# Graph steps: the ratio-and-step search, exponentials first, and the unit diagonal added once in the opening

**Trace summary.** One profiled execution on the slowest core, in us unless ns is written; L12 is line 12 of the kernel. 1 busy time (PEld: TensorE's weight loads), 2 busy tenths in 40 slices (PEclk: granted clock), 3 DMA queues, 4 the chain that ended last, 5 costly groups with the idle time before them and its releaser, 6 DMA issues. The chain is left out here.

```text
span 2681.4 us, 23242 instructions
## 1 busy us (share of the span) xinstructions
PE 2493.2 (93%) x7936; PEld 1099.1 (41%) x7936; DVE 2146.4 (80%) x2433; ACT 1564.2 (58%) x2523; POOL 415.7 (16%) x276
## 2 busy tenths in 40 slices
...
GB/s 247 159 38 126 63 31 38 49 32 30 38 10 30 95 136 81 74 76 92 76 91 52 32 133 32 106 94 95 93 96 87 102 79 62 32 17 49 88 11 85
DMA packets 140845, 198.06 MB, mean 74 GB/s; under 512 B 14440, under 2 KB 88104, under 8 KB 135344
## 3 DMA queue, kind: packets, MB, share of 16 engines
...
## 5 line engine op out<-in xcount | busy, mean ns | idle before, releaser
L659 DVE SCALAR_TENSOR_TENSOR g_junk<-g_prob,g_next_trial 128x2048 uint8<-128x2048 f32 x462 | 1094.3, 2369 | 15.5
L795 ACT ACTIVATE g_junk_act<-g_prob,g_neg_trial 128x2048 uint8<-128x2048 f32 x176 | 352.0, 2000 | 3.4
L791 ACT ACTIVATE g_junk_act<-g_prob,g_neg_trial 128x2048 uint8<-128x2048 f32 x176 | 352.1, 2001 | 2.1
L600 POOL TENSOR_SCALAR g_met_trial<-g_next_trial 128x4 f32<-128x4 f32 (+1 forms) x126 | 157.3, 1249 | 996.3 <-DVE g_next_trial L665 737.9
L1039 PE MATMUL g_psum<-g_B,g_late_room 128*128 128x512 f32 x512 | 233.5, 602 | 15.3 <-ACT g_late_room L712 10.4
L2164 PE MATMUL e_acc<-e_prob,Wh 128*64 128x512 f32 x1024 | 231.0, 601 | 12.7 <-DVE e_prob L2133 12.7
L2133 DVE SCALAR_TENSOR_TENSOR e_prob<-e_source,reach,edge 128x2048 f32<-128x2048 f32 (+1 forms) x128 | 225.0, 1811 | 20.7 <-PE e_acc L2164 11.1
L601 POOL TENSOR_SCALAR g_next_trial<-g_next_trial 128x4 f32<-128x4 f32 (+1 forms) x126 | 228.4, 1813 | 9.0
L991 PE MATMUL g_psum<-room,g_adj_T 128*128 128x512 f32 x512 | 222.9, 592 | 7.4 <-DMA g_adj_T<-in_adj_t_dram 7.4
L1499 PE MATMUL t_psO<-V,t_PT 128*128 128x512 f32 x512 | 228.0, 593 | 0.8 <-ACT t_PT L1390 0.8
L1480 PE MATMUL t_psL<-hT,Wh 128*128 128x512 f32 x512 | 222.5, 592 | 3.8 <-DVE room L1344 2.4
...
## 6 DMA issues: line engine op xcount, KB each, us to landing
...
```

The lines of the kernel that those rows point to most:

```text
L600: nc.gpsimd.tensor_scalar(met_trial[:, k % 2, 0:w], next_trial[:, k % 2, 0:w], hi, None, ALU.mult).then_inc(choices_set, 1)
L659: chain(nc.vector.scalar_tensor_tensor(out=junk[:, :], in0=row, scalar=at[:, m:m + 1], in1=row, op0=ALU.is_ge, op1=ALU.mult, accum_out=mas ...
L791: chain(nc.scalar.activation(junk_act[:, :], row, ACT.Sign, bias=neg_trial[:, :], accum_out=balance[:, :]))
L795: chain(nc.scalar.activation(junk_act[:, :], row, ACT.Relu, bias=neg_trial[:, :], accum_out=excess[:, :]))
```

**Old kernel.**

| what | before |
|---|---|
| time, median of 3 runs | 2688.05 us (2686.79 to 2696.35) |
| time of the profiled execution | 2683.22 us |
| its span | 2681.4 us |
| TensorE (PE) busy | 2493.2 us, 93% |
| VectorE (DVE) busy | 2146.4 us, 80% |
| ScalarE (ACT) busy | 1564.2 us, 58% |
| GpSimd (POOL) busy | 415.7 us, 16% |
| first trial passes of VectorE's paired search, L659 | 462 x 2369 ns |
| ScalarE's sign and relu passes, L791 and L795 | 176 x 2001 ns and 176 x 2000 ns |

**Computes.**

```python
def _L0_gnn_ref(X, S, W1, W2, W3, U1_0, U1_1, U2_0, U2_1, gamma, beta):   # S is adj
    S = S + jnp.eye(n)
    R = S / jnp.clip(S.sum(axis=1, keepdims=True), 1e-12)
    Z, Xf, Xa = 0, X, X
    for s in range(2):
        A = _adj_from_feats(Xa, W1, W2, W3)
        Xf = R @ Xf
        Xa = A @ Xa
        Z = Z + (Xf @ U1s[s] + Xa @ U2s[s])
    return layernorm(X + Z) * gamma + beta

def _adj_from_feats(Xa, W1, W2, W3):
    logits = (Xa @ W1) @ W2 @ (Xa @ W3).T
    # per row: softmax; keep the largest entries until their sum reaches 0.9;
    # softmax again over those kept
    ...
h = jnp.maximum(_layernorm(x), 0.0)
x = x + _L0_gnn_ref(h, adj, ...)
```

**Change tried.**

1. The unit diagonal. Before, `rel` began with the identity times the tile's own rows and a matmul with `diag` (the identity times the row's degree, made by ScalarE per tile) times a stored row. Now the 16 diagonal blocks of adj are loaded in the opening, GpSimd adds the identity to them, and they are stored to `self_dram`; the stream of adj takes one part in eight from there. One matmul and the ScalarE item `dg` go; the stored rows (`Be`, `uye`) are scaled by the degree when they leave PSUM. The weights U1 are loaded after that store.
2. The search. From round 8 on, the trial of the searches that stand alone (ScalarE's, and tile 15 on VectorE) moves by a step of fixed size, added or taken away, in place of a ratio.
3. The order. The exponentials of the first tiles of each step stand ahead of ScalarE's search. ScalarE takes 6 rounds of tile 15 in step 0 (none before) and 7 in step 1 (8 before); VectorE has 15 (21) and 14 (13).
4. The opening. The relu of the layer norm is taken by ScalarE when it copies the transposed rows, and by VectorE later for the rows themselves. The four query pieces have room each (`q_stage`), and the reciprocal of the degrees is made in two parts.

```diff
+            for i in range(NT):
+                sp.dma_start(self_parts[:, i, :, :], io["adj_t"][i, :, i // PART * PART:(i // PART + 1) * PART, :]).then_inc(self_in, 16)
             for i in range(AHEAD):
                 sp.dma_start(degree_row(i), io["adj"][i * P:(i + 1) * P, :]).then_inc(row_first[i], 16)
...
-            for n in range(2):
-                sp.dma_start(U[:, n, :, :], io[f"l0_u1_{n}"].rearrange("(k p) a -> p k a", p=P)).then_inc(u_in, 16)
...
+                    if rest[0] == i // PART:
+                        part = self_dram[i].rearrange("p (j n) -> p j n", j=PART)
...
+                elif what == "selfout":
+                    sp.wait_ge(self_raised, PART)
+                    sp.dma_start(self_dram.rearrange("i p n -> p i n"), self_parts.rearrange("p i j n -> p i (j n)"))\
+                        .then_inc(self_out, 16)
+                elif what == "u1":
+                    sp.wait_ge(self_out, 16)
+                    for n in range(2):
+                        sp.dma_start(U[:, n, :, :], io[f"l0_u1_{n}"].rearrange("(k p) a -> p k a", p=P)).then_inc(u_in, 16)
...
-q0out:0.0 q0out:0.1 q:0.0 q:0.1 q0out:0.2 adj:0.0.0 q0out:0.3 adj:0.0.1 q:0.2 q:0.3 adj:0.0.2 adj:0.0.3 adj:0.0.4 row:0.5
+q0out:0.0 selfout:0.0 q0out:0.1 u1:0.0 q:0.0 q:0.1 q0out:0.2 adj:0.0.0 q0out:0.3 adj:0.0.1 q:0.2 q:0.3 adj:0.0.2 adj:0.0.3 adj:0.0.4 row:0.5
...
-deg:0.3 deg:0.4 exp:0.0 deg:0.5 exp:0.1 S:0.0 R:0.0 exp:0.2 deg:0.6 exp:0.3 deg:0.7 S:0.0 R:0.0 exp:0.4 exp:0.5 deg:0.8 deg:0.9
+deg:0.3 deg:0.4 exp:0.0 exp:0.1 exp:0.2 deg:0.5 exp:0.3 deg:0.6 exp:0.4 deg:0.7 exp:0.5 deg:0.8 S:0.0 Be:1.0 R:0.0 Be:0.0
...
+            pool.wait_ge(id_made, 2)
+            pool.wait_ge(self_in, 16 * NT)
+            for j in range(PART):
+                blocks = self_parts[:, j::PART, j, :]
+                nc.gpsimd.tensor_tensor(blocks, blocks, ident[:, :].unsqueeze(1).broadcast_to([P, NT // PART, P]), ALU.add).then_inc(self_raised, 1)
...
+                    if k >= FINE_FROM:
+                        chain(nc.scalar.activation(neg_trial[:, :], reached[:, :], ACT.Identity, scale=step, bias=neg_trial[:, :]))
+                        continue
                     chain(nc.scalar.activation(factor[:, :], reached[:, :], ACT.Identity, scale=spread[:, k:k + 1],
                                                bias=middle[:, k:k + 1]))
...
-                    nc.tensor.matmul(bank, ident[:, :], rows[:, i, :], start=True, stop=False)
                     m = loads["f" if s else "c", s, i]
                     pe.wait_ge(in_loaded[m % 2], 16 * (m // 2 + 1))
-                    pe.wait_ge(diag_made, related[s, i] + 1)
-                    nc.tensor.matmul(bank, diag[:, :], row_in[:, m % 2, :], start=False, stop=False).then_inc(diag_used, 1)
+                    nc.tensor.matmul(bank, ident[:, :], row_in[:, m % 2, :], start=True, stop=False)
```

More of the change, by code:

```diff
@@ L18 @@
 BISECT_STEPS = 21
+DEGREE_PART = 8
+FINE_FROM = 8
 class Chain:
@@ L118 @@
 B:1.5 B:0.5 B:1.6 B:0.6 B:1.7 B:0.7 B:1.8 B:0.8 B:1.9 B:0.9 B:1.10 B:0.10 B:1.11 B:0.11 B:1.12 B:0.12 B:1.13 B:0.13 B:1.14
[L119 to L122, removed]
@@ L123 @@
-mm:0.3.1 tr:0.3.3 mm:0.3.2 tr:0.4.0 scores:0.12 mm:0.3.3 tr:0.4.1 turn:0.3 mm:0.4.0 kq:0.3 tr:0.4.2 mm:0.4.1 tr:0.4.3 mm:0.4.2
-scores:0.13 mm:0.4.3 tr:0.5.0 tr:0.5.1 turn:0.4 uy:0.3 kq:0.4 ue:0.3 uy:0.4 ue:0.4 mm:0.5.0 scores:0.14 tr:0.5.2 rel:0.8
-mm:0.5.1 tr:0.5.3 mm:0.5.2 mm:0.5.3 turn:0.5 rel:0.9 kq:0.5 uy:0.5 ue:0.5 tr:0.6.0 tr:0.6.1 mm:0.6.0 tr:0.6.2 mm:0.6.1 tr:0.6.3
+B:0.14 B:1.15 B:0.15 rel:0.0 scores:0.6 rel:0.1 scores:0.7 rel:0.2 rel:0.3 scores:0.8 tr:0.0.0 tr:0.0.1 rel:0.4 mm:0.0.0
@@ new lines @@
+scores:0.9 tr:0.0.2 rel:0.5 mm:0.0.1 tr:0.0.3 mm:0.0.2 mm:0.0.3 tr:0.1.0 tr:0.1.1 turn:0.0 mm:0.1.0 kq:0.0 tr:0.1.2 mm:0.1.1
+tr:0.1.3 mm:0.1.2 tr:0.2.0 mm:0.1.3 tr:0.2.1 turn:0.1 uy:0.0 kq:0.1 ue:0.0 uy:0.1 scores:0.10 ue:0.1 mm:0.2.0 tr:0.2.2 rel:0.6
+scores:0.11 mm:0.2.1 tr:0.2.3 mm:0.2.2 mm:0.2.3 tr:0.3.0 tr:0.3.1 turn:0.2 mm:0.3.0 kq:0.2 tr:0.3.2 mm:0.3.1 tr:0.3.3 mm:0.3.2
+mm:0.3.3 tr:0.4.0 tr:0.4.1 turn:0.3 uy:0.2 kq:0.3 ue:0.2 uy:0.3 scores:0.12 ue:0.3 mm:0.4.0 tr:0.4.2 rel:0.7 scores:0.13
@@ L126 @@
+mm:0.4.1 tr:0.4.3 mm:0.4.2 mm:0.4.3 tr:0.5.0 tr:0.5.1 turn:0.4 mm:0.5.0 scores:0.14 kq:0.4 tr:0.5.2 mm:0.5.1 tr:0.5.3 mm:0.5.2
+mm:0.5.3 turn:0.5 uy:0.4 kq:0.5 ue:0.4 uy:0.5 ue:0.5 rel:0.8 rel:0.9 tr:0.6.0 tr:0.6.1 mm:0.6.0 tr:0.6.2 mm:0.6.1 tr:0.6.3
 mm:0.6.2 mm:0.6.3 tr:0.7.0 tr:0.7.1 mm:0.7.0 turn:0.6 tr:0.7.2 mm:0.7.1 kq:0.6 tr:0.7.3 mm:0.7.2 mm:0.7.3 tr:0.8.0 tr:0.8.1
-uy:0.6 turn:0.7 ue:0.6 kq:0.7 uy:0.7 ue:0.7 mm:0.8.0 tr:0.8.2 mm:0.8.1 tr:0.8.3 mm:0.8.2 tr:0.9.0 mm:0.8.3 tr:0.9.1 mm:0.9.0
@@ L128 @@
-tr:0.9.2 turn:0.8 mm:0.9.1 kq:0.8 tr:0.9.3 mm:0.9.2 mm:0.9.3 tr:0.10.0 tr:0.10.1 xw:0.0 xw:0.1 mm:0.10.0 turn:0.9 tr:0.10.2
-uy:0.8 mm:0.10.1 tr:0.10.3 xw:0.2 mm:0.10.2 xw:0.3 scores:0.15 mm:0.10.3 turn:0.10 kq:0.9 ue:0.8 uy:0.9 kq:0.10 ue:0.9 uy:0.10
-ue:0.10 tr:0.14.0 tr:0.14.1 mm:0.14.0 tr:0.14.2 mm:0.14.1 tr:0.14.3 mm:0.14.2 mm:0.14.3 turn:0.14 tr:0.11.0 kq:0.14 tr:0.11.1
+turn:0.7 uy:0.6 kq:0.7 ue:0.6 uy:0.7 ue:0.7 mm:0.8.0 tr:0.8.2 mm:0.8.1 tr:0.8.3 mm:0.8.2 mm:0.8.3 tr:0.9.0 tr:0.9.1 mm:0.9.0
@@ L131 @@
+turn:0.8 tr:0.9.2 mm:0.9.1 kq:0.8 tr:0.9.3 mm:0.9.2 mm:0.9.3 tr:0.10.0 tr:0.10.1 xw:0.0 xw:0.1 mm:0.10.0 turn:0.9 tr:0.10.2
+uy:0.8 mm:0.10.1 scores:0.15 tr:0.10.3 xw:0.2 mm:0.10.2 xw:0.3 mm:0.10.3 turn:0.10 kq:0.9 ue:0.8 uy:0.9 kq:0.10 ue:0.9 uy:0.10
+ue:0.10 tr:0.14.0 tr:0.14.1 mm:0.14.0 tr:0.14.2 mm:0.14.1 tr:0.14.3 mm:0.14.2 mm:0.14.3 turn:0.14 kq:0.14 tr:0.11.0 tr:0.11.1
 mm:0.11.0 tr:0.11.2 mm:0.11.1 tr:0.11.3 mm:0.11.2 mm:0.11.3 tr:0.12.0 tr:0.12.1 turn:0.11 mm:0.12.0 kq:0.11 tr:0.12.2 mm:0.12.1
-tr:0.12.3 mm:0.12.2 mm:0.12.3 tr:0.13.0 tr:0.13.1 uy:0.11 turn:0.12 mm:0.13.0 kq:0.12 tr:0.13.2 mm:0.13.1 tr:0.13.3 mm:0.13.2
@@ L133 @@
[L133 to L141, removed]
@@ L142 @@
-tr:1.7.2 rel:1.13 mm:1.7.1 tr:1.7.3 mm:1.7.2 mm:1.7.3 tr:1.8.0 tr:1.8.1 mm:1.8.0 tr:1.8.2 rel:1.15 mm:1.8.1 tr:1.8.3 mm:1.8.2
+tr:0.12.3 mm:0.12.2 mm:0.12.3 tr:0.13.0 tr:0.13.1 turn:0.12 mm:0.13.0 kq:0.12 tr:0.13.2 mm:0.13.1 tr:0.13.3 mm:0.13.2 mm:0.13.3
+turn:0.13 tr:0.15.0 tr:0.15.1 kq:0.13 km:0.15.0 km:0.15.1 tr:0.15.2 tr:0.15.3 km:0.15.2 km:0.15.3 scores:1.0 scores:1.1
+scores:1.2 scores:1.3 scores:1.4 scores:1.5 uy:0.14 ue:0.14 uy:0.11 ue:0.11 uy:0.12 ue:0.12 uy:0.13 ue:0.13 mm:0.15.0 mm:0.15.1
@@ new lines @@
+mm:0.15.2 mm:0.15.3 turn:0.15 uy:0.15 ue:0.15 rel:0.10 rel:0.11 rel:0.12 rel:0.13 rel:0.14 rel:0.15 scores:1.6 rel:1.0
+scores:1.7 rel:1.1 tr:1.0.0 scores:1.8 tr:1.0.1 rel:1.2 mm:1.0.0 scores:1.9 tr:1.0.2 rel:1.3 mm:1.0.1 tr:1.0.3 mm:1.0.2
+scores:1.10 mm:1.0.3 tr:1.1.0 tr:1.1.1 mm:1.1.0 tr:1.1.2 rel:1.4 mm:1.1.1 tr:1.1.3 mm:1.1.2 mm:1.1.3 tr:1.2.0 tr:1.2.1 mm:1.2.0
+tr:1.2.2 rel:1.5 mm:1.2.1 tr:1.2.3 mm:1.2.2 mm:1.2.3 tr:1.3.0 tr:1.3.1 mm:1.3.0 tr:1.3.2 rel:1.6 mm:1.3.1 tr:1.3.3 mm:1.3.2
+mm:1.3.3 tr:1.4.0 tr:1.4.1 scores:1.11 mm:1.4.0 tr:1.4.2 rel:1.7 mm:1.4.1 tr:1.4.3 mm:1.4.2 mm:1.4.3 scores:1.12 tr:1.5.0
@@ L143 @@
+tr:1.5.1 rel:1.8 mm:1.5.0 scores:1.13 tr:1.5.2 rel:1.9 mm:1.5.1 tr:1.5.3 scores:1.14 mm:1.5.2 mm:1.5.3 rel:1.10 scores:1.15
+rel:1.14 tr:1.6.0 tr:1.6.1 rel:1.11 mm:1.6.0 tr:1.6.2 mm:1.6.1 tr:1.6.3 rel:1.12 mm:1.6.2 mm:1.6.3 tr:1.7.0 tr:1.7.1 rel:1.13
+mm:1.7.0 tr:1.7.2 rel:1.15 mm:1.7.1 tr:1.7.3 mm:1.7.2 mm:1.7.3 tr:1.8.0 tr:1.8.1 mm:1.8.0 tr:1.8.2 mm:1.8.1 tr:1.8.3 mm:1.8.2
 mm:1.8.3 tr:1.9.0 tr:1.9.1 mm:1.9.0 tr:1.9.2 mm:1.9.1 tr:1.9.3 mm:1.9.2 mm:1.9.3 tr:1.10.0 tr:1.10.1 mm:1.10.0 tr:1.10.2
-mm:1.10.1 tr:1.10.3 mm:1.10.2 ku:1.0 jm:1.0 tr:1.14.0 mm:1.10.3 tr:1.14.1 mm:1.14.0 tr:1.14.2 mm:1.14.1 tr:1.14.3 mm:1.14.2
+mm:1.10.1 tr:1.10.3 mm:1.10.2 mm:1.10.3 ku:1.0 jm:1.0 tr:1.14.0 tr:1.14.1 mm:1.14.0 tr:1.14.2 mm:1.14.1 tr:1.14.3 mm:1.14.2
@@ L154 @@
[L154 to L158, removed]
@@ new lines @@
+R:0.14 uee:0.9 S:0.15 uye:0.10 R:0.15 uee:0.10 S:0.15 R:0.15 pt:0.14.0 pt:0.14.1 S:0.15 R:0.15 pt:0.14.2 S:0.15 pt:0.14.3
+R:0.15 S:0.15 xa:0.14 R:0.15 xat:0.14 S:0.15 kqe:0.14 pt:0.11.0 pt:0.11.1 R:0.15 pt:0.11.2 pt:0.11.3 xa:0.11 pt:0.12.0
+pt:0.12.1 xat:0.11 pt:0.12.2 pt:0.12.3 xa:0.12 pt:0.13.0 pt:0.13.1 kqe:0.11 xat:0.12 pt:0.13.2 pt:0.13.3 xa:0.13 kqe:0.12
+xat:0.13 pt:0.15.0 pt:0.15.1 kqe:0.13 pt:0.15.2 pt:0.15.3 kqe:0.15 exp:1.0 exp:1.1 exp:1.2 exp:1.3 exp:1.4 S:1.0 exp:1.5 R:1.0
+S:1.0 uye:0.14 R:1.0 uee:0.14 S:1.0 uye:0.11 R:1.0 uee:0.11 S:1.0 R:1.0 uye:0.12 uee:0.12 S:1.0 R:1.0 uye:0.13 S:1.0 uee:0.13
@@ new lines @@
+R:1.5 pt:1.0.2 S:1.5 exp:1.9 R:1.5 S:1.5 R:1.5 S:1.5 R:1.5 pt:1.0.3 S:1.5 R:1.5 S:1.5 pt:1.1.0 pt:1.1.1 xa:1.0 rele:1.3 R:1.5
+pt:1.1.2 S:1.5 exp:1.10 R:1.5 S:1.5 R:1.5 S:1.5 R:1.5 pt:1.1.3 S:1.10 R:1.10 S:1.10 pt:1.2.0 pt:1.2.1 xa:1.1 rele:1.4 R:1.10
+pt:1.2.2 S:1.10 R:1.10 S:1.10 R:1.10 S:1.10 R:1.10 S:1.10 pt:1.2.3 R:1.10 S:1.10 pt:1.3.0 pt:1.3.1 xa:1.2 rele:1.5 R:1.10
```

(66 more changed lines are left out.)

218 lines of the change are left out of this document (106 added, 112 removed).

**Predicted.** The prediction took VectorE and TensorE, nearly full together, to bound the step bodies, with gaps at turn and ramp. Its terms, 12 + 8 + 3 + 5 + 3 = 31 us saved, stood behind a forecast of 2657 us, range 2634 to 2679.

**After the run.** Run time went down by 1.0%.

The kernel after takes 2663.0 us (median of 4 runs, 2660.87 to 2663.86), the kernel before 2691.1 us in the same comparison (median of 4 runs, 2686.79 to 2696.35). The ratio is 0.9896, with a 95% interval of 0.9880 to 0.9911: 28 us, or 1.0%, faster.

What follows compares the result with a forecast made beforehand.

Steps and rivals of the forecast that it cites:

- the direction: Whole kernel: faster, with chance 0.83, against 0.13 for the same and 0.04 for slower.
- the sum, 31 us: Whole kernel: the expected savings added up, 12 + 8 + 3 + 5 + 3 = 31 us.
- the ramps: Stretch after a step's first scores: less VectorE idling before row maxima, 8 us saved in step 1, 3 in step 0.
- the turn: Between the steps: some 12 of VectorE's 18 us saved, because TensorE's own tail becomes the limit.
- the bodies: Main stretch of each step, VectorE and TensorE nearly full together: 5 us saved from faster ScalarE searches.
- the tail: End of step 1, taken to be bound by TensorE: 3 us saved.
- the opening: Kernel start: first query load also waits behind the store of the diagonal blocks and U1, an estimated 7 us lost.
- Freed time on one engine pays only where that engine ends the wait: Step bodies, VectorE 502 and TensorE 494 of 520 us busy in step 1: time freed on one engine need not shorten them.
- The matmul that went: Relation tiles: one pair of 2 x 595 ns leaves each of 32, freeing 32.9 us of TensorE.
- the one round more: Step 1, VectorE's search of tile 15: one round gained, costing 3 us.
- ScalarE's cheaper rounds: ScalarE's eight full searches: one 295 ns operation leaves 13 of 21 rounds, about 31 us freed, 5 us saved overall.
- The 20 us or more that would have made the kernel slower: Kernel start, the strongest rival: store and wait hold SyncE, first scores 20 us or more later, about 2704 us; slower 0.04.

**Why the prediction was right, and where its steps were off.**

The main cause of the 28 us is a pair that works only together: ScalarE's search no longer stands between the first exponentials of each step, and its rounds are one small operation shorter, so that the rounds put off can be made up. The two ramps, from the first scores to the first paired search round, fell from 38.2 to 22.7 us and from 33.1 to 19.4 us, 29 us together. With the lists of all engines in the new order but the old, longer rounds, the old matmuls, the diagonals that ScalarE makes per tile (12.8 us) and the old opening, the kernel took 2690.0 us against 2690.9 before: nothing gained. With everything else of the change and one operation of 203 ns put back into each of 96 rounds it took 2683.7 us, 20.7 us more than the kernel after. With everything else and the old order in the ramps it took 2684.1 us, 21 us more, and its ramps were 34.3 and 33.1 us long. Each half, missing, costs three quarters of the gain. The cheaper rounds alone, on the kernel before, were not run.

Not all of the 29 us is the order's: put back, it made the ramps 25.3 us longer. The other 4 us, all in step 0, fit two things that stood in that ramp before and not after: a wait of 4.0 us of ScalarE for a row of adj, and the 1.3 us in which it loads its table for the exponentials, which it now does in the opening. No run separates them.

This is why order and rounds need each other. Rounds taken out of a ramp must be done later, where ScalarE has hardly any idle time: in the kernel after it is busy for 594 of the 620 us from 100 to 720 us. The lengths of the bodies show the trade (a body runs from the first paired round to the end of the paired searches; all in us):

| kernel | ramp 0 | body 0 | VectorE busy in body 0 | ramp 0 and body 0 |
|---|---|---|---|---|
| before: rounds in the ramp, long | 38.2 | 644.9 | 625.9 | 683.1 |
| new order alone: rounds after it, long | 25.2 | 661.7 | 626.1 | 686.9 |
| after, with the longer rounds | 22.9 | 659.7 | 626.4 | 682.6 |
| after: rounds after the ramp, short | 22.7 | 648.5 | 626.2 | 671.2 |

Long rounds after a short ramp make the body 11 to 13 us longer than short ones do; the gain of the ramp goes there. VectorE's own work in the body is the same in all four, within 0.5 us. What differs is how long it waits for scores: 5.2, 21.9, 18.8 and 7.4 us, in the order of the table, between 100 and 720 us.

Point by point:

- The range and the direction held: 2657 us was forecast, within 2634 to 2679, and 2663.0 was measured. That the sum, 31 us, came so near to the 28 measured is luck. It leaves out the 7 us that the forecast itself gives back in the opening; with them it is 24. And its terms missed on both sides: by the two profiles the ramps gave 29.2 us for 11 forecast, the turn 8.9 for 12, the bodies lost 1 for 5 gained, the tail lost 3.0 for 3 gained, and the opening lost 8.1.
- "Freed time on one engine pays only where that engine ends the wait" held. The matmul that went frees 33 us of TensorE; put back, it cost 6.5 us. The forecast had given it 3 us, in a tail of step 1 (from the end of its paired searches to the next phase) bound by TensorE. That place was wrong: the tail takes 78.5 us with and without the matmul, and the loss stands in the body of step 1, 661.3 us instead of 655.1. The tail became 3.0 us longer, which fits the one round more that VectorE has there, 2.9 us: six kernels with 14 rounds took 78.5 to 78.8 us, the two with 13 took 74.7 and 75.5. The forecast names this round, at 3 us, but its sum does not hold it.
- The ramps were mis-sized. The forecast had 8 us for step 1 and 3 for step 0; they gave 13.6 and 15.6. The reason named, ScalarE's search between the exponentials, is the right one: with it put back 21 us were lost. The price could be read in the trace of before: two rounds of 6.1 us stand between the exponentials of step 0's ramp.
- ScalarE's cheaper rounds were the step that failed. They were put down as 5 us of shorter bodies, beside the ramps and independent of them. The bodies did not shorten (+3.6 and -2.6 us). VectorE fills them, and had waited only 5.2 us for scores in that of step 0, so there was little to gain. What the cheaper rounds do is to hold the gain of the ramps, and there they are worth 20.7 us by the operation put back. The freed time itself was nearly right: 31 us for 13 rounds in each of eight searches, where the trace has 12 in each, 96 x 295 ns or 28 us.
- The turn (from the end of step 0's paired searches to the first scores of step 1) was forecast at 12 us of the 18 us that VectorE is spared when ScalarE takes six rounds of the last tile, for the reason that TensorE would become the limit. It gave 8.9 us in the trace, and the kernel took 8.5 us more with the six rounds put back on VectorE. The limit was another: VectorE waited 9.6 us for ScalarE's six rounds.
- The opening was forecast at 7 us lost, to the store of the diagonal blocks and U1 ahead of the first query load. It lost 8.1 us by the two profiles, 5 to 10 by those of the other kernels, and TensorE waited 8.5 us for just that load, which was issued at 42.5 us instead of 35.4. The 20 us or more that would have made the kernel slower did not come. Moving U1 behind the first queries was not tried.

The costs of ScalarE's small operations go in equal steps. On one element per partition the traces have 203 ns for an operation with a fixed scale and no bias from memory, 295 ns with one per-partition operand and 387 ns with two. The Trainium skill, "ScalarE: Activation LUTs", section "What ACT_TABLE_LOAD costs", states that each such operand adds about 93 ns; the trace agrees, with 92 ns at each step.
